# Weight checks spread over earlier groups, and the branch on their result moved into the last projection group

## The chip, the cores and the metric

The kernel runs on one core of one Trainium2 chip. The metric is device time in microseconds (us) of one execution. The engines are TensorE (PE, with its weight loads PEld), VectorE (DVE), ScalarE (ACT), GpSimd (POOL) and SyncE (SP, which issues the DMAs). Each has its own instruction stream, and they meet at semaphores.

## The reference

One block of a gated cross-attention model on x of 16 x 128 x 512 with a context of the same shape: a retention-like attention, and a feed-forward network with ternary weights.

```python
# attention: xh = layernorm(x), k = v = context; h = 4 heads of 128
scores = einsum('bshe,bthe->bhst', Q, K) / sqrt(hd);  masked = scores * Dn
A = maximum(abs(masked.sum(axis=0)), 1.0)             # summed over the batch
O = einsum('hst,bthe->bshe', A, V)
Y = (O - mean) / sqrt(var + GN_EPS) * gn_gamma + gn_beta
x = x + tanh(g_xattn) * ((relu(xh @ wg_w) * Y) @ wo_w)
# feed-forward: gate_w, up_w (1408 x 512), down_w (512 x 1408), entries -1, 0, 1
xf = layernorm(x)
x = x + tanh(g_ffn) * ((silu(xf @ gate_w.T * gate_s) * (xf @ up_w.T * up_s)) @ down_w.T * down_s)
```

## The kernel before

The 16 batch entries are worked on in 4 groups of 4 (512 tokens), in three stages. Stage A goes over the groups for scores and gate. Stage B (here the projection groups) goes over them for O, Y and the product with wo. Stage C goes over them for the feed-forward network, in 11 chunks of 128 hidden units. Products that need full precision are made from a high part (float32r) and a low part, so that one product is two or three matmuls.

**The branch.** If all feed-forward weights have empty low 16 bits, as ternary weights have, two float32r matmuls are exact; otherwise stage C needs full float32 matmuls. The kernel decides this at run time. ACT reads the low halves of each of the 11 weight chunks (`w_check`, line 638, output to a scrap tile `junk`, the sum to a column of `losum`). PE sums over the partitions with a matmul with ones (line 518), DVE takes the maximum (`loall`, line 976) and compares it with 0 (`flag`, line 980). PE loads the flag into a register (line 616) and branches: the "then" body holds all of stage C in float32, the "else" body, which these inputs take, all of stage C in float32r. Only PE branches.

**A projection group on PE** (`B_group`): blocks 0 and 1 of transposes of the normalised O (`zT_block`, line 460, four transposes each, into two PSUM banks in turn); then the O matmuls of the next group, or in the last group the second half of the last tile of the group before (`wo_tile(g - 1, 3, (2, 3))`, six matmuls); blocks 2 and 3; then the product with wo, four tiles of 12 matmuls (lines 333 to 335). In the last group the transposes of the first normalised feed-forward input (`x2T_tile`, line 488) stand before the last tile. Each transposed block goes through a chain on other engines: ACT scales it (line 714), DVE multiplies by the gate (872), ACT makes the high part (726), DVE the low part (877, semaphore `wyl_ok`). Block k of transposes waits for the low part of block k - 2, whose bank it takes.

**DVE and ACT in the last group.** DVE adds the residual (885), takes the statistics of the first feed-forward group (892, 898), and once ACT has made the square root (731) the reciprocal (902) and the normalisations (907); later the low parts for stage C (912), which the first matmul of stage C (535) waits for. ACT runs four weight checks before that square root. The groups 0 to 2 end on ACT with one check, the square root of the next group (644), and up to two more checks.

Of the kernel before, what the change touches and what calls it, by code (L numbers as in the profile page):

```python
# [43 lines left out]
ALU = mybir.AluOpType  # L44
# [4 lines left out]
H = D // P  # L49
INTER = 1408  # L50
CH = INTER // P
# [26 lines left out]
W_HOME = (104, 96, 110, 116, 122, 128, 134, 32, 38, 44, 50)  # L78
W_OF_S, W_OF_W, W_OF_O = range(1, 5), range(5, 7), range(7, CH)
W_COPIES = (range(0, 4), range(4, 8), range(8, CH))  # L80
CHECKS = ((0,), (1, 2, 3), (4, 5, 6), (7, 8, 9, 10))
FLAG_BANK = 6


def build(nc, x, ctxT, WhT, Wh, wg, wo, wffn, smalls, down_s, mask, out):
    base = -(-nc.sbuf_base // 64) * 64
    with ExitStack() as ctx:
        def at(name, offset, shape, dt=F32):
            return nc.alloc_sbuf_tensor_at(name, [P] + shape, dt, offset=base + int(offset))
# [34 lines left out]
        wo_raw = at("wo_raw", 176 * KB, [H, D])  # L124
        wo_lo = at("wo_lo", 176 * KB, [H, D], F32R)
        hd_sb = at("hd_sb", 168 * KB, [2, 2, NT], F32R)
        junk = at("junk", 140 * KB, [WROW], mybir.dt.bfloat16)
        x2n_sb = at("x2n_sb", 176 * KB, [GB, D])
        sum_sb = at("sum_sb", 176 * KB, [GB, D])
        z_sb = at("z_sb", 184 * KB, [GB, D])  # L130
# [74 lines left out]
        def bank(i):  # L205
            return ps[:, i, :]
# [123 lines left out]
        def _(pe):  # L330
# [97 lines left out]
            def ahead_of_first(g):  # L428
                return not (isinstance(g, int) and g == 0)
# [20 lines left out]
            def zT_block(g, k):  # L450
                if k == 0:
                    pe.wait_ge(z_ok, GB * (g + 1))
                if k < 2 and not ahead_of_first(g):
                    pe.wait_ge(w_ok, H * (GROUPS - 1) + k + 2)
                if k >= 2:
                    pe.wait_ge(wyl_ok, H * g + k - 1)
                elif ahead_of_first(g):
                    pe.wait_ge(wyl_ok, H * g + k - 1)
                for b in range(GB):
                    mm = pe.transpose(bank(Z_BANKS[k % 2])[:, b * S:(b + 1) * S],  # L460
                                      z_sb[:, b, k * P:(k + 1) * P], ident[:])
                mm.then_inc(zt_mm, 1)
# [16 lines left out]
            def wo_tile(g, b, blocks=range(H)):  # L479
                if blocks[0] == 0:  # L480
                    pe.wait_ge(x2_ok, GB * g + b - 1)
                for k in blocks:
                    mm = wo_part(g, b, k)
                mm.then_inc(wo_mm if blocks[-1] == H - 1 else wo_half, 1)
# [9 lines left out]
                A_group(g)  # L494
            A_group(GROUPS - 1, before_last_w=first_O)

            def B_group(g, first=False, last=False, hold=False):


                zT_block(g, 0)  # L500
                zT_block(g, 1)
                if last:
                    wo_tile(g - 1, 3, (2, 3))
                else:
                    pe.wait_ge(a_lo_ok, 1)
                    O_heads(g + 1, range(H))
                if first:
                    pe.wait_ge(wo_ok, H)
                    pe.wait_ge(w_ok, H * GROUPS)
                zT_block(g, 2)  # L510
                zT_block(g, 3)
                wo_first_tiles(g)
                wo_tile(g, 2)
                if last:
                    pe.wait_ge(ones_ok, 1)
                    pe.wait_ge(pad_ok, 1)
                    pe.wait_ge(losum_ok, CH)
                    pe.matmul(bank(FLAG_BANK)[:, 0:CH + 1], ones[:], losum[:], start=True, stop=True
                              ).then_inc(flag_mm, 1)
                    for b in range(GB):  # L520
                        pe.wait_ge(x2n_ok, b + 1)
                        x2T_tile(x2n0_sb[:, b, :], bank(O_BANK0 + b))
                wo_tile(g, 3, (0, 1) if hold else range(H))

            B_group(0, first=True)
            with pe.Fori(1, GROUPS - 2) as g:
                B_group(g)
            B_group(GROUPS - 2, hold=True)
            B_group(GROUPS - 1, last=True)

            def x_by_w(dst, x_hi, x_lo, c, cols, start, stop, short):
# [81 lines left out]
            pe.wait_ge(flag_ok, 1)  # L615
            some_low_bits = pe.value_load(flag[0:1, 0:1], min_val=0, max_val=1)
            with pe.If(some_low_bits != 0):
                C_all(short=False)
            with pe.Else():
                C_all(short=True)  # L620


        @block.scalar
        def _(act):
# [45 lines left out]
            def A_group(g, first=False, last=False):  # L670
                if first:
                    T_out(g)
                    V_out(g, 0)
                    std_group(0, 0)
                    for b in range(1, GB):
                        V_out(g, b)
                    for b in range(GB):
                        xT_out(g, b)
                else:
                    V_out(g, 0)  # L680
                    V_out(g, 1)
                    act.wait_ge(s_mm, g)
                    T_out(g)
                    xT_out(g, 0)
                    xT_out(g, 1)
                    V_out(g, 2)
                    V_out(g, 3)
                    xT_out(g, 2)
                    xT_out(g, 3)
                if not last:  # L690
                    std_group(g + 1, 0)
                for e in range(H):
                    if last and e == 1:
                        act.wait_ge(a_ok, 1)
                        nc.scalar.activation(a_hi[:], aT_sb[:], ACT.Copy).then_inc(a_hi_ok, 1)
                        act.wait_ge(wo_in, 16)
                        for k in range(H):
                            nc.scalar.activation(wo_hi[:, k, :], wo_raw[:, k, :], ACT.Copy).then_inc(wo_hi_ok, 1)
                    if last and e == 2:
                        std_group(GROUPS, 1)  # L700
                        act.wait_ge(am_ok, 1)
                        v_hi_part(1)
                    act.wait_ge(w_mm, H * g + e + 1)
                    nc.scalar.activation(wT_sb[:, e, tokens(g)], bank(W_BANKS[e]), ACT.Relu  # L704
                                         ).then_inc(w_ok, 1)
# [33 lines left out]
            for g in range(GROUPS):  # L739
                y_block(g, 0)  # L740
                y_block(g, 1)
                wy_hi_block(g, 0)
                wy_hi_block(g, 1)
                y_block(g, 2)
                y_block(g, 3)
                wy_hi_block(g, 2)
                wy_hi_block(g, 3)
                if g + 2 < GROUPS:
                    v_hi_part(g + 2)
                w_check(CHECKS[g][0])  # L750
                if g < GROUPS - 1:
                    std_group(GROUPS + g + 1, 1)
                for c in CHECKS[g][1:]:
                    w_check(c)
            std2_tiles(0, GB)
            for b in range(GB):
# [31 lines left out]
        def _(dve):  # L788
# [133 lines left out]
            dve.wait_ge(ds_in, 16)  # L922
            dve.wait_ge(tanh_ok, 1)
            nc.vector.tensor_scalar(dsg_sb[:], dsg_sb[:], tg[:, 1:2], None, ALU.mult).then_inc(dsg_ok, 1)
            def B_group(g, first=False, last=False):
                if not first and not last:
                    residual(g - 1, 3)
                wy_mul(g, 0)
                wy_mul(g, 1)
                wy_lo_block(g, 0)  # L930
                wy_lo_block(g, 1)
                if last:
                    residual(g - 1, 3)

                def stats(b):
                    if last:
                        x2_stats(0, b)
                    else:
                        O_stats(g + 1, b)
                stats(0)  # L940
                if not last:
                    stats(1)
                wy_mul(g, 2)
                wy_mul(g, 3)
                wy_lo_block(g, 2)
                wy_lo_block(g, 3)
                if last:
                    stats(1)
                stats(2)
                if last:  # L950
                    residual(g, 0)
                    stats(3)
                    x2_mean(0)
                else:
                    stats(3)
                    residual(g, 0)
                    O_mean()
                    residual(g, 1)
                    O_rstd(g + 1)
                    for b in range(GB):  # L960
                        O_norm(b)
                    residual(g, 2)

            B_group(0, first=True)
            with dve.Fori(1, GROUPS - 1) as g:
                B_group(g)
            B_group(GROUPS - 1, last=True)
            x2_rstd(1, 0, GB)
            dve.wait_ge(rstd2_ok, 1)
# [2 lines left out]
            residual(GROUPS - 1, 1)  # L972
            x2_norm(x2n0_sb, 0, 2)
            x2_norm(x2n0_sb, 0, 3)
            dve.wait_ge(flag_mm, 1)
            nc.vector.tensor_reduce(loall[:], bank(FLAG_BANK)[:, 0:CH + 1], mybir.AxisListType.X, ALU.max
                                    ).then_inc(loall_ok, 1)
            residual(GROUPS - 1, 2)
            dve.wait_ge(loall_ok, 1)
            nc.vector.tensor_scalar(flag[:], loall[:], 0.0, None, ALU.is_gt).then_inc(flag_ok, 1)  # L980
            for b in range(GB):
                x2_lo(0, b, bank(O_BANK0 + b))
            residual(GROUPS - 1, 3)
# [110 lines left out]
```

## Time and profile before

| what | us |
|---|---|
| median of 3 runs | 425.48 (424.8 to 425.57) |
| the profiled execution's own time | 425.88 |
| its span, first to last instruction | 423.7 |
| PE busy | 409.9 (97%) |
| DVE, ACT, POOL busy | 199.1, 165.0, 65.4 |

The span is 2.2 us less than the profiled execution's time. All times of the trace count from the span's start. Matmuls are pipelined: in a run of them one begins every 0.23 us and is shown with 0.39 us. The granted clock of TensorE has two levels, 2.4 GHz (1.00) and 1.2 GHz (0.50); its mean over the span is 0.996.

### The profile page before, as it was taken

To read this page: it belongs to the slowest core of one execution; us is meant where nothing else is said; L and a number is where in the kernel's file an instruction comes from. 1 tells how busy PE (TensorE), PEld (TensorE's weight loads), DVE (VectorE), ACT (ScalarE), POOL (GpSimd) and SP (SyncE) were. 2 spreads that over 40 slices of the span, in tenths; PEclk is the share of its full clock that TensorE was granted. 3 is DMA by queue.
4 is the path that set the end of the run, shared out by engine and by line. 5 is a ranking of instruction groups with operands and counts; after the bars stand their busy time and mean duration, and the time that the engine had idled before them with its cause. 6 is when DMAs were issued, how large, how long until landed. Compare 5 with 4: busy or idle time off the path is not lost.

```text
span 423.7 us, 5371 instructions
## 1 busy us (share of the span) xinstructions
PE 409.9 (97%) x1994; PEld 339.2 (80%) x1994; DVE 199.1 (47%) x368; ACT 165.0 (39%) x276; POOL 65.4 (15%) x57
## 2 busy tenths in 40 slices
PE   7999999999999988799999999999999999999993
PEld 5989898878788766688888888888888888888882
DVE  1751617037988997275235522236322246322235
ACT  4718272655657777125223222223322223222220
POOL 0470312319404000000000400000400002200002
PEclk9999999999999999999999999999999999999998
DMA  8793939164224000000000200000200000200002
GB/s 289 287 339 116 366 99 381 49 242 145 122 106 193 0 2 2 3 0 2 0 2 0 99 2 0 0 2 1 99 0 0 0 0 7 93 1 0 2 0 99
DMA packets 8116, 33.33 MB, mean 79 GB/s; under 512 B 1008, under 2 KB 1008, under 8 KB 7280
## 3 DMA queue, kind: packets, MB, share of 16 engines
q1 hardware_dynamic: 8096, 33.05, 21.0%
q8 instruction: 14, 0.23, 0.2%
q14 instruction: 6, 0.05, 0.0%
HBM read 28.85 MB, written 12.85 MB: 98 GB/s over the span
## 4 chain that ended last, share of the span: by engine, by line
PE 91%; DVE 3%; ACT 2%; DMA 1%; issue 1%; SPq 0%; DVEq 0%; ACTq 0%
PE ps L535 19%; PE ps L536 19%; PE ps L543 9%; PE ps L542 9%; PE ps L333 7%; PE ps L335 7%; PE ps L334 7%; PE ps L352 3%; PE ps L405 3%; PE ps L361 2%; PE ps L460 2%; PE ps L488 1%; ACT junk L638 1%; PE ps L373 1%; DMA ctx_sb<-in_ctxT 1%
## 5 line engine op out<-in xcount | busy, mean ns | idle before, releaser
L535 PE MATMUL ps<-x2h_sb,w_sb 128*128 128x512 f32 x352 | 137.1, 390 | 2.2 <-issue 2.2
L536 PE MATMUL ps<-x2l_sb,w_sb 128*128 128x512 f32 x352 | 137.0, 389 | 0.0
L992 DVE SCALAR_TENSOR_TENSOR ps<-ps,small,silu_sb 128x512 f32<-128x512 f32 x44 | 33.4, 759 | 119.7 <-PE ps L536 117.4
L535 PEld LDWEIGHTS ps<-x2h_sb,w_sb 128*128 128x128 f32 x352 | 66.1, 188 | 16.7 <-issue 2.6
L536 PEld LDWEIGHTS ps<-x2l_sb,w_sb 128*128 128x128 f32 x352 | 66.1, 188 | 13.6
L542 PE MATMUL ps<-w_sb,hd_sb 128*128 128x512 f32 x176 | 69.0, 392 | 0.0
L543 PE MATMUL ps<-w_sb,hd_sb 128*128 128x512 f32 x176 | 68.5, 389 | 0.0
L768 ACT ACTIVATE silu_sb<-ps,small 128x512 f32<-128x512 f32 x44 | 30.4, 690 | 87.1 <-PE ps L536 87.1
L775 ACT ACTIVATE hd_sb<-ps 128x512 fp32r<-128x512 f32 x44 | 26.4, 600 | 88.0 <-DVE ps L992 85.9
L325 POOL TENSOR_TENSOR x_sb<-sum_sb,x_sb 128x512 f32<-128x512 f32 x14 | 18.0, 1316 | 270.0 <-DVE sum_sb L1031 270.0
L995 DVE TENSOR_TENSOR hd_sb<-ps,hd_sb 128x512 fp32r<-128x512 f32 x44 | 30.4, 692 | 31.0 <-ACT hd_sb L775 31.0
L542 PEld LDWEIGHTS ps<-w_sb,hd_sb 128*128 128x128 f32 x176 | 33.1, 188 | 6.7
L543 PEld LDWEIGHTS ps<-w_sb,hd_sb 128*128 128x128 f32 x176 | 33.1, 188 | 6.6
L818 DVE TENSOR_TENSOR xTl_sb<-ps,xTh_sb 128x512 fp32r<-128x512 f32 x16 | 11.1, 692 | 39.3 <-ACT xTh_sb L668 39.2
L333 PE MATMUL ps<-xTh_sb,wg_hi 128*128 128x512 f32 x64 | 25.7, 402 | 0.0
L333 PE MATMUL ps<-wo_hi,wy_hi 128*128 128x512 f32 x64 | 25.6, 400 | 0.0
L335 PE MATMUL ps<-wo_hi,wy_lo 128*128 128x512 f32 x64 | 25.0, 391 | 0.0
L335 PE MATMUL ps<-xTh_sb,wg_lo 128*128 128x512 f32 x64 | 25.0, 390 | 0.0
L334 PE MATMUL ps<-wo_lo,wy_hi 128*128 128x512 f32 x64 | 24.9, 390 | 0.0
L334 PE MATMUL ps<-xTl_sb,wg_hi 128*128 128x512 f32 x64 | 24.9, 389 | 0.0
L303 POOL TENSOR_TENSOR ctx_lo<-ctx_sb,ctx_hi 128x512 fp32r<-128x512 f32 x12 | 17.4, 1484 | 36.1 <-DVE ctx_hi L834 36.1
L704 ACT ACTIVATE wT_sb<-ps 128x512 f32<-128x512 f32 (+1 forms) x16 | 9.6, 598 | 29.4 <-PE ps L335 29.4
(103 smaller groups left out, 510.4 us busy)
## 6 DMA issues: line engine op xcount, KB each, us to landing
w_copy<-in_wffn SPq DMA_DIRECT2D x11, 768.0 KB, 9.8
w_sb<-w_copy SPq DMA_DIRECT2D x11, 768.0 KB, 5.8
out_x<-x_sb SPq DMA_DIRECT2D x16, 256.0 KB, 2.0
x_sb<-in_x SPq DMA_DIRECT2D x3, 1024.0 KB, 13.8
ctx_sb<-in_ctxT SPq DMA_DIRECT2D x3, 1024.0 KB, 4.7
ctx_sb<-in_ctxT SPq DMA_DIRECT2D x2, 512.0 KB, 5.0
x_sb<-in_x SPq DMA_DIRECT2D x2, 512.0 KB, 6.8
wg_raw<-in_wg SPq DMA_DIRECT2D x1, 1024.0 KB, 9.1
```

Of the source, the lines that this page charges most:

```text
L325: nc.gpsimd.tensor_tensor(x_sb[:, t, :], sum_sb[:, t % GB, :], x_sb[:, t, :], ALU.add).then_inc(fin_ok, 1)
L333: pe.matmul(dst, whi, mhi, start=start, stop=False)
L334: pe.matmul(dst, whi, mlo, start=False, stop=False)
L335: return pe.matmul(dst, wlo, mhi, start=False, stop=stop)
L535: pe.matmul(dst, w_sb[c][:, cols], x_hi, start=start, stop=False)
L536: return pe.matmul(dst, w_sb[c][:, cols], x_lo, start=False, stop=stop)
L542: pe.matmul(dst, hd_hi, w_sb[c][:, 2 * D:], start=start, stop=False)
L543: return pe.matmul(dst, hd_lo, w_sb[c][:, 2 * D:], start=False, stop=stop)
L768: nc.scalar.activation(silu_sb[:, c % 2, :], bank(GU_BANKS[c % 2][0]), ACT.Silu, scale=small[:, GS0 + c:GS0 + c + 1]).then_inc(silu_ok, 1)
L775: nc.scalar.activation(hd_sb[:, c % 2, 0, :], bank(GU_BANKS[c % 2][1]), ACT.Copy).then_inc(hdh_ok, 1)
L992: nc.vector.scalar_tensor_tensor(u, u, small[:, US0 + c:US0 + c + 1], silu_sb[:, c % 2, :], ALU.mult, ALU.mult).then_inc(hd_ok, 1)
L995: nc.vector.tensor_tensor(hd_sb[:, c % 2, 1, :], u, hd_sb[:, c % 2, 0, :].bitcast(F32), ALU.subtract).then_inc(hdl_ok, 1)
```

## The change

ACT's checks are made earlier: two in the last group of stage A, three in projection group 0, four in group 1, two in group 2, none in the last. The scrap tile moves to another place, since the checks now run while its old one is in use. PE's flag sum stands in group 2, before the six matmuls that are left of it, and takes the bank of the transposes' odd blocks, so block 1 of the last group waits for DVE's reduction. DVE reduces and writes the flag in group 2, which is taken out of its loop. PE's last group is cut in two: its opening (two blocks of transposes and the six matmuls), then the wait for the flag, its load and the branch, and the rest of the group stands at the head of both bodies.

```diff
-CHECKS = ((0,), (1, 2, 3), (4, 5, 6), (7, 8, 9, 10))
-FLAG_BANK = 6
+CHECKS_A = (0, 1)
+CHECKS_B = ((2, 3, 4), (5, 6, 7, 8), (9, 10), ())
+FLAG_BANK = Z_BANKS[1]
...
-        junk = at("junk", 140 * KB, [WROW], mybir.dt.bfloat16)
+        junk = at("junk", 192 * KB, [WROW], mybir.dt.bfloat16)
...
             def zT_block(g, k):
...
+                if isinstance(g, int) and g == GROUPS - 1 and k == 1:
+                    pe.wait_ge(loall_ok, 1)
...
+            def flag_sum():
+                pe.wait_ge(ones_ok, 1)
+                pe.wait_ge(pad_ok, 1)
+                pe.wait_ge(losum_ok, CH)
+                pe.matmul(bank(FLAG_BANK)[:, 0:CH + 1], ones[:], losum[:], start=True, stop=True
+                          ).then_inc(flag_mm, 1)
+
+            def B_group(g, first=False, hold=False):
                 zT_block(g, 0)
                 zT_block(g, 1)
-                if last:
-                    wo_tile(g - 1, 3, (2, 3))
-                else:
-                    pe.wait_ge(a_lo_ok, 1)
-                    O_heads(g + 1, range(H))
+                pe.wait_ge(a_lo_ok, 1)
+                O_heads(g + 1, range(H))
...
                 wo_first_tiles(g)
                 wo_tile(g, 2)
-                if last:
-                    pe.wait_ge(ones_ok, 1)
-                    pe.wait_ge(pad_ok, 1)
-                    pe.wait_ge(losum_ok, CH)
-                    pe.matmul(bank(FLAG_BANK)[:, 0:CH + 1], ones[:], losum[:], start=True, stop=True
-                              ).then_inc(flag_mm, 1)
-                    for b in range(GB):
-                        pe.wait_ge(x2n_ok, b + 1)
-                        x2T_tile(x2n0_sb[:, b, :], bank(O_BANK0 + b))
+                if hold:
+                    flag_sum()
                 wo_tile(g, 3, (0, 1) if hold else range(H))
+
+            def B_last_opening(g):
+                zT_block(g, 0)
+                zT_block(g, 1)
+                wo_tile(g - 1, 3, (2, 3))
+
+            def B_last_rest(g):
+                zT_block(g, 2)
+                zT_block(g, 3)
+                wo_first_tiles(g)
+                wo_tile(g, 2)
+                for b in range(GB):
+                    pe.wait_ge(x2n_ok, b + 1)
+                    x2T_tile(x2n0_sb[:, b, :], bank(O_BANK0 + b))
+                wo_tile(g, 3)
...
-            B_group(GROUPS - 1, last=True)
-
+            B_last_opening(GROUPS - 1)
...
             pe.wait_ge(flag_ok, 1)
             some_low_bits = pe.value_load(flag[0:1, 0:1], min_val=0, max_val=1)
             with pe.If(some_low_bits != 0):
+                B_last_rest(GROUPS - 1)
                 C_all(short=False)
             with pe.Else():
+                B_last_rest(GROUPS - 1)
                 C_all(short=True)
...
+                        w_check(CHECKS_A[0])
+                    if last and e == 3:
+                        w_check(CHECKS_A[1])
...
-                w_check(CHECKS[g][0])
+                early = 2 if g == GROUPS - 2 else 1
+                for c in CHECKS_B[g][:early]:
+                    w_check(c)
                 if g < GROUPS - 1:
                     std_group(GROUPS + g + 1, 1)
-                for c in CHECKS[g][1:]:
+                for c in CHECKS_B[g][early:]:
                     w_check(c)
...
+                    if flag_here:
+                        dve.wait_ge(flag_mm, 1)
+                        nc.vector.tensor_reduce(loall[:], bank(FLAG_BANK)[:, 0:CH + 1], mybir.AxisListType.X,
+                                                ALU.max).then_inc(loall_ok, 1)
                     residual(g, 2)
+                    if flag_here:
+                        dve.wait_ge(loall_ok, 1)
+                        nc.vector.tensor_scalar(flag[:], loall[:], 0.0, None, ALU.is_gt).then_inc(flag_ok, 1)
...
-            with dve.Fori(1, GROUPS - 1) as g:
+            with dve.Fori(1, GROUPS - 2) as g:
                 B_group(g)
+            B_group(GROUPS - 2, flag_here=True)
             B_group(GROUPS - 1, last=True)
...
-            dve.wait_ge(flag_mm, 1)
-            nc.vector.tensor_reduce(loall[:], bank(FLAG_BANK)[:, 0:CH + 1], mybir.AxisListType.X, ALU.max
-                                    ).then_inc(loall_ok, 1)
             residual(GROUPS - 1, 2)
-            dve.wait_ge(loall_ok, 1)
-            nc.vector.tensor_scalar(flag[:], loall[:], 0.0, None, ALU.is_gt).then_inc(flag_ok, 1)
```

## Rows read from the trace of the kernel before

**Rows 1.** The page's chain of work that ended last: shares of the span by engine.
```profile
PE 91%; DVE 3%; ACT 2%; DMA 1%; issue 1%; SPq 0%; DVEq 0%; ACTq 0%
```

**Rows 2.** The list of PE's waits: us in total, times, longest.
```profile
PE ps L535 <- issue: 2.2, 1, 2.2
```

**Rows 3.** Timeline of PE, 149 to 172 us: start, length, instruction, idle before.
```profile
149.56 1.09 PE L460 MATMUL ps<-ident,z_sb 128*128 128x128 f32 x8
...
153.15 1.33 PE L460 MATMUL ps<-ident,z_sb 128*128 128x128 f32 x8 [1.10 <-DVE wy_lo L877]
154.23 0.47 PE L333 MATMUL ps<-wo_hi,wy_hi 128*128 128x512 f32 x1
...
162.37 0.39 PE L335 MATMUL ps<-wo_hi,wy_lo 128*128 128x512 f32 x1
163.46 0.36 PE L518 MATMUL ps<-losum,ones 128*128 128x12 f32 x2 [0.70 <-ACT junk L638]
...
165.93 1.11 PE L488 MATMUL ps<-ident,x2n_sb 128*128 128x128 f32 x8 [0.46 <-DVE x2n_sb L907]
166.80 0.47 PE L333 MATMUL ps<-wo_hi,wy_hi 128*128 128x512 f32 x1
...
169.42 0.39 PE L335 MATMUL ps<-wo_hi,wy_lo 128*128 128x512 f32 x1
171.96 0.50 PE L535 MATMUL ps<-x2h_sb,w_sb 128*128 128x512 f32 x1 [2.16 <-issue]
```

**Rows 4.** Timeline of ACT, 103 to 164 us.
```profile
103.65 0.60 ACT L704 ACTIVATE wT_sb<-ps 128x512 f32<-128x512 f32 x1 [2.09 <-PE ps L335]
...
142.10 1.47 ACT L638 ACTIVATE junk<-w_sb 128x1536 bf16<-128x1536 uint16 x1
...
145.44 0.30 ACT L644 ACTIVATE std<-mv,eps 128x4 f32<-128x4 f32 x1 [1.78 <-DVE mv L856]
...
163.23 0.28 ACT L731 ACTIVATE std<-l_mv,eps 128x4 f32<-128x4 f32 x1
```

**Rows 5.** The scrap tile's instructions: ns of one (min/median/max), first and last start.
```profile
L638 ACT ACTIVATE junk<-w_sb x11: 1468/1484/1486, 112.7 to 161.7; 128x1536 bf16<-128x1536 uint16 x11
L638 ACT ACTIVATION_READ_ACCUMULATOR junk<-w_sb x11: 185/188/193, 114.0 to 163.1; 128x1 f32 x11
```

**Rows 6.** Timeline of DVE, 145 to 170 us.
```profile
145.03 0.38 DVE L856 BATCH_NORM_AGGREGATE mv<-st 128x2 f32<-128x6 f32 x4
...
149.42 0.74 DVE L885 SCALAR_TENSOR_TENSOR x_sb<-ps,tg,x_sb 128x512 f32 x1
...
160.14 0.38 DVE L898 BATCH_NORM_AGGREGATE l_mv<-l_st 128x2 f32<-128x6 f32 x4
...
163.75 1.00 DVE L907 TENSOR_SCALAR x2n_sb<-x_sb,l_mv,rstd 128x512 f32<-128x512 f32 x2
...
166.24 0.17 DVE L976 TENSOR_REDUCE loall<-ps 128x1 f32<-128x12 f32 x1
...
166.98 0.15 DVE L980 TENSOR_SCALAR flag<-loall 128x1 int32<-128x1 f32 x1
167.04 2.48 DVE L912 TENSOR_TENSOR x2l_sb<-ps,x2h_sb 128x512 fp32r<-128x512 f32 x4
```

**Rows 7.** The flag's register load by PE's sequencer: ns of one, first and last start.
```profile
L616 PEldq TENSOR_LOAD <-flag x1: 489/489/489, 167.2 to 167.2; - x1
```

**Rows 8.** DMA view of 160 to 175 us in 40 slices; all of it instructions.
```profile
GB/s 0 0 0 0 22 0 0 22 0 0 0 0 0 0 0 0 0 0 0 0 0 0 0 0 0 44 0 0 0 0 0 0 0 44 0 0 0 0 0 0
```

**Rows 9.** Busy us by stretch: PE, PEld, DVE, ACT, POOL, granted clock, DMA share, GB/s.
```profile
132.00:136.00 4.00, 4.00 (x23) 3.42 (x22) 3.13 (x5) 1.79 (x3) 0.10 (x1) 1.00 0.03 10
```

**Rows 10.** The same view of the gap before stage C and of the end.
```profile
169.40:172.00 2.60, 0.44 (x3) 0.04 (x1) 0.87 (x2) 0.00 (x0) 0.00 (x0) 1.00 0.02 6
...
415.90:420.00 4.10, 1.26 (x6) 0.72 (x4) 4.07 (x6) 0.00 (x0) 2.79 (x2) 1.00 0.24 89
420.00:423.70 3.70, 0.00 (x0) 0.00 (x0) 0.62 (x1) 0.00 (x0) 0.07 (x1) 0.59 0.49 185
```

More of the change, by code:

```diff
@@ L495, in _ @@
             A_group(GROUPS - 1, before_last_w=first_O)
-            def B_group(g, first=False, last=False, hold=False):
+            def flag_sum():
[5 more added lines that the diff above has]
+            def B_group(g, first=False, hold=False):
                 zT_block(g, 0)
                 zT_block(g, 1)
-                if last:
-                    wo_tile(g - 1, 3, (2, 3))
-                else:
-                    pe.wait_ge(a_lo_ok, 1)
-                    O_heads(g + 1, range(H))
+                pe.wait_ge(a_lo_ok, 1)
+                O_heads(g + 1, range(H))
                 if first:
@@ L924, in _, with B_group @@
             nc.vector.tensor_scalar(dsg_sb[:], dsg_sb[:], tg[:, 1:2], None, ALU.mult).then_inc(dsg_ok, 1)
-            def B_group(g, first=False, last=False):
+            def B_group(g, first=False, last=False, flag_here=False):
                 if not first and not last:
```

## The prediction

> **What bounds the kernel now.** I read the chain of work first: TensorE (PE) holds 91% of it [rows 1], so only time in which PE stands still, or does work that could go elsewhere, is to be had. The list of PE's waits says where it stands still: its longest single wait in 424 us is 2.2 us before the first matmul of the feed-forward stage (line 535), and no semaphore ends it; it is "issue" [rows 2]. Third, the timeline of PE around that place, from the opening of the last projection group to the start of the feed-forward stage [rows 3]. The reader is to see four things there: 1.10 us of idle time at 153.15 before the third block of transposes (the chain ACT, DVE, ACT, DVE behind the first block); a run of 36 matmuls from 154.23 to 162.37; then the flag matmul 0.70 us late because of ACT's weight checks and the transposes late behind it; and the gap of 2.16 us up to 171.96. ACT's rows say why the transposes are late: the square root for them runs at 163.23, behind the last weight checks, of 1.48 us and a read of 0.19 us each [rows 4, 5], although the statistics that it waits for were there at 160.5 [rows 6].
>
> **What the gap of 2.16 us is.** The flag is written at 166.98 and its register load starts at 167.2 and takes 0.49 us [rows 6, 7], while PE still works through the last 12 matmuls: the sequencer runs ahead of the array. The first matmul behind the branch starts at 171.96, so from the flag instruction to the first matmul behind the branch it is 171.96 - 166.98 = 4.98 us. The operands were ready before: the four low parts start at 167.04 and take 2.48 us in all, to 169.52 [rows 6]. In the DMA view of 160 to 175 us, whose slices are 0.375 us, the queue for instructions moves data at 169.4 and again at 172.4 [rows 8]; the first transfer lies between the load and the first matmul. So I read the 4.98 us as load, jump to the far "else" body and fetch of its instructions; 2.8 us of it lie under the 12 matmuls and 2.16 us are bare. The Trainium skill ("Runtime: NRT & Kernel Launch", section Instruction fetch mechanics) says that a taken branch out of the prefetched pages forces a fetch before execution goes on; the transfer at 169.4 agrees. By that rule moving the branch moves the stall with it, and it speaks against this change.
>
> **The change, part by part.**
>
> *Weight checks moved away from the last group.* Each costs 1.48 + 0.19 = 1.67 us of ACT [rows 5], and four of them leave the last group. In their new places they lie in ACT's idle time. The least of it stands before the last gate copy, 2.09 us ahead of 103.65 [rows 4], so 0.42 us are left there; if it were missing, the copy would be late by one check. In group 2 the two checks before the square root run from 142.10 to 142.10 + 2 x 1.67 = 145.44, which is when that square root starts now [rows 4]: cost 0 to 0.1 us; I take 0. The weights are there: between 132 and 136 us the DMA engines are busy for 0.03 of the time [rows 9], so the last of them have landed before the checks of group 2 read them, and group 1 reads the two that were issued before those. Were one late there, ACT's scaling of the next group would stand behind it, and PE behind that.
>
> *Flag sum one group earlier.* PE gets there at about 147.9 (before the last six matmuls ahead of 149.56); the eleventh check ends at about 145.4. No wait, and 2.5 us of margin. The matmul itself occupies PE for 0.36 us [rows 3], at most 0.5 with the switch of type. It delays the transposes at 149.56 by 0.2 to 0.5 us; that is hidden, because PE stands still behind them anyway (below). In the old place it vanishes.
>
> *The new wait before the second block of transposes.* The reduction follows the normalisations, which end at 149.42, and takes 0.17 us [rows 6]; the second block would start at about 150.0. Cost nothing; if uncovered, 0.2 us.
>
> *Flag read and branch in the middle of the last group.* This is the cost. DVE: reduction at 149.42, then the residual, and the flag 0.74 behind the reduction (as 166.24 and 166.98 [rows 6]): flag at 150.16. PE's sequencer has to be there: behind the reduction it has 20 instructions to hand out (8 for transposes, 12 for six matmuls); now the last normalisation ends at about 166.3 and the load begins at 167.2 [rows 6, 7], with 32 handed out in between, so 20 take 0.6 us at most, to about 150.3. So the flag is last, and the first instruction behind the branch starts at 150.16 + 4.98 = 155.14. Queued behind it stand all of PE's last group, and through it ACT's and DVE's. Now that block starts at 153.15 [rows 3]: **1.99 us later**. Bounds: nothing is lost if a branch is as cheap as a loop's (below); up to 3.9 us if the sequencer doesn't run ahead here. I take 1.99, because a row shows this very branch.
>
> A little comes back: the third and fourth blocks take 1.33 us now, since the fourth waits for DVE too, against 1.09 in the opening [rows 3]. At 155.14 both low parts are long done: 0.24 us. So the matmuls run 1.99 - 0.24 = 1.75 us later: first 155.98, last of the 36 at 164.12, PE free at 164.35.
>
> *What the transposes cost then.* The statistics also shift by 1.75: the aggregation at 161.89, with the square root 0.41 behind it (as 145.03 and 145.44 [rows 4, 6]) at 162.30, as ACT is free. From square root to first normalisation it is 163.75 - 163.23 = 0.52, so 162.82; four normalisations and the residual between them take 166.24 - 163.75 = 2.49, so the last ends at 165.31 [rows 4, 6]. PE finds the first two ready at 164.35 and ends on the fourth: 165.31 + 0.09 + 0.44 (half of 166.80 - 165.93) = 165.84 [rows 3]. The last 12 matmuls take 169.42 - 166.80 + 0.23 = 2.85, so PE is free at **168.7**. DVE: residual to 165.97, four low parts in 2.48 to 168.45, and 0.1 to PE: 168.55, just in time. No branch is left there, so the feed-forward stage starts at 168.7 instead of 171.96: **3.2 us gained**. It can be set against the idle time: 2.16 + 0.70 + 0.36 and 0.8 us around the transposes go, 1.75 comes in, with 0.9 of further overlap of transposes and matmuls. After that nothing changes: the same instructions, in the same loops. The profiled execution's own time is 425.88 for a span of 423.7; 425.88 - 3.2 = 422.7. The median shown is 425.48, 0.4 lower, so I forecast 422.3.
>
> **Rivals.**
>
> 1. *The branch is nearly free (420.8).* The loops of this stage branch back too, and no other wait by issue stands among PE's [rows 2]. If the fetch were hidden here, the block would wait only for the low parts, which the flag sum makes 0.3 us later: start 153.45, and the gain is 3.2 + 1.69 - 0.24 = 4.7. Against it: this branch's own 4.98 us, and a loop's target was executed just before. The Trainium skill ("Advanced Engine Details and Errata", section Control Flow Timing) gives about 108 ns for a compare-and-branch; with that as an estimate the body would come at about 151.1, well inside the old wait. The rows show 4.98 us, and do not agree for a far target.
> 2. *The sequencer doesn't run ahead (424.2).* If the load starts only when the six matmuls are through, at about 152.3 (150.65 and six times 0.23 with a tail), instead of 150.38, 1.9 us more are lost: gain 1.3. Against it: the load at 167.2 stood in front of ten unfinished matmuls [rows 3, 7].
> 3. *A second fetch is bare too (425.3).* The second transfer comes 3.0 us behind the first [rows 8]. Were the target near the end of a fetched piece, PE would stall a second time, by up to 3.0 us, and the gain would be 0.2. Before, there was no second stall behind 171.96, and the code ahead of the target is as long as now, since what is taken out before the branch stands again in the first body.
> 4. *Slower: PE's clock falls (over 426.3).* PE will be idle from about 152.4 to 155.14, 2.7 us, longer than anywhere in this stretch now. The gap before 171.96 left the granted clock at 1.00 (2.4 GHz), but after the last matmul, at 417, it fell inside 420 to 423.7, where the mean is 0.59: at 1.2 GHz from about 420.7, 3.5 us behind [rows 10]. At half rate every us of matmuls costs half a us more; to eat 3.2 us and 0.85 more it must last for 8.1 us of matmuls. It decides only if 2.7 us of idleness suffice and the recovery is that slow.
>
> **How the numbers follow.** The forecast 0.66 (its own range, 421.5 to 423.5, from the flag's bounds and 0.3 either way in the transposes), rival 1 0.11, rival 2 0.07, rival 3 0.10, rival 4 0.06. One part in 500 of this time, 0.85 us, is about what a measurement tells from no change. Faster by more than that: forecast and rivals 1 and 2, 0.84, less 0.02 for small waits adding up: 0.82. Within it: rival 3 and these, 0.12. Slower: 0.06. The range runs from rival 1 with 0.2 to spare, 420.6, to 424.8, which takes in rival 2 and leaves out most of 3 and all of 4.
>
> **What the profile of the changed kernel would show.** Right: no weight check after 146; a gap of PE of about 2.7 us before the third block of transposes, put down to issue, with an instruction transfer at about 152.7 and the flag's load at about 150.4; the square root at about 162.3; and the feed-forward stage's first matmul directly behind the last projection matmul, near 168.7. Wrong: a load much later than 150.4 (rival 2), no gap (rival 1), two gaps (rival 3), a granted clock under 1.00 between 153 and 165 (rival 4), or PE waiting for the low parts at the start of the feed-forward stage, which my sum misses by only 0.15 us.

## The result, and the profile after

The changed kernel takes 423.59 us (median of 20 runs, 420.91 to 424.91) against 425.56 us for the kernel before (20 runs, 424.45 to 429.28): ratio 0.9935, interval 0.9916 to 0.9953, that is 2.8 us faster by the ratio and 2.0 by the medians. The forecast was 422.3 with 3.2 us gained; the time lies in the range of 420.6 to 424.8, just outside the 421.5 to 423.5 that the forecast gave for itself. The profiled execution has a span of 420.6 us. Spans of one kernel differ by up to 2.2 us (419.8 and 422.0 in the two profiles of e4's kernel below) for a reason far from the change (PE's first loads: the wait for the context is 0.8 us long before, 1.2 after, 1.5 and 2.9 in those two), so the places are compared by a stretch: **from the first transposes of the last projection group to the first feed-forward matmul**. Before, 149.56 to 171.96, 22.40 us [rows 3]; after, 149.16 to 169.03, 19.87 us: 2.53 us less.

The timeline of PE in that stretch, changed kernel (start, length, instruction, idle before):

```profile
149.16 1.04 PE L463 MATMUL ps<-ident,z_sb 128*128 128x128 f32 x8
...
151.19 0.40 PE L336 MATMUL ps<-wo_hi,wy_lo 128*128 128x512 f32 x1
154.00 1.97 PE L463 MATMUL ps<-ident,z_sb 128*128 128x128 f32 x8 [2.42 <-DVE wy_lo L896]
155.62 0.78 PE L334 MATMUL ps<-wo_hi,wy_hi 128*128 128x512 f32 x1
...
157.03 0.40 PE L334 MATMUL ps<-wo_hi,wy_hi 128*128 128x512 f32 x1
...
164.30 0.39 PE L336 MATMUL ps<-wo_hi,wy_lo 128*128 128x512 f32 x1
164.53 1.91 PE L491 MATMUL ps<-ident,x2n_sb 128*128 128x128 f32 x16
166.19 0.48 PE L334 MATMUL ps<-wo_hi,wy_hi 128*128 128x512 f32 x1
...
168.81 0.39 PE L336 MATMUL ps<-wo_hi,wy_lo 128*128 128x512 f32 x1
169.03 0.39 PE L547 MATMUL ps<-x2h_sb,w_sb 128*128 128x512 f32 x1
```

The late end of the projection is gone: the 16 transposes follow the 36 matmuls, the last 12 matmuls follow those, and the feed-forward stage follows without the gap of 2.16 us. In its place there is a gap of 2.42 us before 154.00, and the eight transposes behind it take 1.97 us, where they took 1.33 before [rows 3].

DVE, changed kernel:

```profile
148.78 0.16 DVE L983 TENSOR_REDUCE loall<-ps 128x1 f32<-128x12 f32 x1
...
149.52 0.14 DVE L988 TENSOR_SCALAR flag<-loall 128x1 int32<-128x1 f32 x1
...
151.94 1.36 DVE L896 TENSOR_TENSOR wy_lo<-ps,wy_hi 128x512 fp32r<-128x512 f32 x2
...
163.03 1.00 DVE L926 TENSOR_SCALAR x2n_sb<-x_sb,l_mv,rstd 128x512 f32<-128x512 f32 x2
```

The profile names DVE's low part as the releaser of the gap. Here it is wrong: the low part that the transposes need is the first of the two at 151.94 and done at 152.6, 1.4 us before PE starts. What came last is the branch: flag at 149.52, its load by PE's sequencer at 149.7, and in the DMA view of 145 to 160 us (slices of 0.375 us) an instruction transfer at 151.4:

```profile
L628 PEldq TENSOR_LOAD <-flag x1: 492/492/492, 149.7 to 149.7; - x1
...
GB/s 0 0 0 0 0 0 0 0 0 0 0 0 0 0 0 0 0 44 0 0 0 0 0 0 0 0 44 0 0 0 0 0 22 0 0 0 0 0 0 0
```

The view by stretches (busy us of PE, PEld, DVE, ACT, POOL, granted clock, DMA share, GB/s) shows why the transposes are slow:

```profile
150.00:153.58 3.58, 1.59 (x8) 0.98 (x6) 3.00 (x5) 2.41 (x4) 0.00 (x0) 1.00 0.02 5
153.58:156.99 3.41, 2.99 (x11) 2.76 (x12) 1.89 (x4) 1.73 (x3) 0.00 (x0) 0.50 0.02 5
156.99:165.00 8.01, 8.01 (x39) 6.62 (x38) 6.85 (x16) 1.18 (x3) 0.00 (x0) 1.00 0.01 2
```

In the gap the granted clock falls to 0.50 (1.2 GHz), and it stays there until 156.99. The Trainium skill ("TensorE: Matmul & The Clock Gate", section Part 1: The HAM clock gate (the "warmup" mystery)) has a busy array at 2.4 GHz and an idle one at 1.2 GHz; the rows agree, 1.00 while PE worked and 0.50 from 153.58 on, inside the gap. ACT's checks are where they should be: the scrap tile's instructions run from 94.8 to 143.3, against 112.7 to 161.7 [rows 5], and the gate copy and the square root of group 2 wait for nothing new:

```profile
103.35 0.60 ACT L721 ACTIVATE wT_sb<-ps 128x512 f32<-128x512 f32 x1 [0.64 <-PE ps L336]
...
144.90 0.30 ACT L658 ACTIVATE std<-mv,eps 128x4 f32<-128x4 f32 x1
...
162.49 0.30 ACT L748 ACTIVATE std<-l_mv,eps 128x4 f32<-128x4 f32 x1 [4.37 <-DVE l_mv L917]
```

### The profile page after: what moved, and what is told of

It reads as the page before. It is cut to its first block, busy times and chain, and to the rows that moved or that the text cites. A ratio compares the mean times of both kernels' runs of the same rounds, so it can differ in the third digit from the quotient of the medians.

```text
span 420.6 us, 5340 instructions
## 1 busy us (share of the span) xinstructions
PE 409.2 (97%) x1994; PEld 340.5 (81%) x1994; DVE 199.3 (47%) x368; ACT 164.8 (39%) x276; POOL 65.3 (16%) x57
## 4 chain that ended last, share of the span: by engine, by line
PE 96%; DVE 2%; DMA 1%; issue 0%; SPq 0%; ACT 0%
PE ps L548 19%; PE ps L547 19%; PE ps L554 9%; PE ps L555 9%; PE ps L334 8%; PE ps L336 8%; PE ps L335 8%; PE ps L353 3%; PE ps L406 3%; PE ps L463 2%; PE ps L362 2%; PE ps L491 2%; PE ps L374 1%; DMA ctx_sb<-in_ctxT 1%; PE ps L440 1%; DVE sum_sb L1053 1%
```

## The experiments

Theories. **Fetch**: behind the branch PE stalls until the instructions of a far target have come, wherever the branch stands. **Checks**: the gain comes from the transposes that no longer wait for the checks, and the place of the branch brings nothing. **Clock**: the idle gap makes the clock fall, and that costs time. Rivals: load and branch cost the 4.5 us by themselves; the place of the branch is what gains.

The table is worked out from each profile's timeline of PE (first transposes of the last group, third block, first feed-forward matmul) beside the timed ratio to the kernel before.

| kernel | first | third block | feed-forward | stretch, us | ratio, interval |
|---|---|---|---|---|---|
| before | 149.56 | 153.15 | 171.96 | 22.40 | 1 |
| changed | 149.16 | 154.00 | 169.03 | 19.87 | 0.9935, 0.9916 to 0.9953 |
| e1 changed, bodies swapped | 150.04 | 153.57 | 167.55 | 17.51 | 0.9888, 0.9869 to 0.9906 |
| e2 before, bodies swapped | 150.04 | 153.63 | 170.13 | 20.09 | 0.9954, 0.9938 to 0.9970 |
| e3 changed, gap filled | 149.98 | 154.82 | 168.50 | 18.52 | 0.9927, 0.9906 to 0.9947 |
| e4 changed, branch in old place | 149.23 | 152.76 | 168.03 | 18.80 | 0.9903, 0.9887 to 0.9919 |
| e5 e4, bodies swapped | 150.93 | 154.46 | 168.40 | 17.47 | 0.9880, 0.9858 to 0.9901 |
| e6 changed, near target | 149.53 | 153.06 | 167.01 | 17.48 | 0.9884, 0.9860 to 0.9908 |
| e7 before, checks alone | 148.88 | 152.47 | 168.53 | 19.65 | 0.9924, 0.9902 to 0.9946 |
| e8 changed, no branch | 150.53 | 154.06 | 168.00 | 17.47 | 0.9893, 0.9866 to 0.9920 |
| e9 changed again | 149.72 | 154.85 | 169.87 | 20.15 | 0.9958, 0.9938 to 0.9978 |
| e10 e4 again | 151.32 | 154.85 | 170.21 | 18.89 | 0.9928, 0.9904 to 0.9952 |
| e11 e3 again | 150.18 | 155.09 | 168.75 | 18.57 | 0.9930, 0.9911 to 0.9949 |

e1 to e4 ran on one chip, one after the other, and so did e5 to e7 and e8 to e11, each time beside runs of the kernel before.

### e1, the bodies swapped

```diff
-            with pe.If(some_low_bits != 0):
+            with pe.If(some_low_bits == 0):
                 B_last_rest(GROUPS - 1)
-                C_all(short=False)
+                C_all(short=True)
             with pe.Else():
                 B_last_rest(GROUPS - 1)
-                C_all(short=True)
+                C_all(short=False)
```

> The changed kernel with the two bodies in the other order: the test is flag == 0, the float32r body comes first and is fallen into, the float32 body is the far one. Theory (the stall in the last group is the fetch of a far target): no transfer of instructions between the flag's load and the body, the third block of transposes starts when the low part of the first block is done, about 0.7 to 1.0 us earlier than in the changed kernel, PE idles for some 1.5 us, the clock stays at 1.00 there, and the time is about 2 us below the changed kernel, ratio to the kernel before 0.988 to 0.991. Rival (load, compare and branch themselves take the 4.5 us): the gap and the drop of the clock stay, ratio 0.993 as the changed kernel.

PE's timeline of e1:

```profile
150.04 1.03 PE L463 MATMUL ps<-ident,z_sb 128*128 128x128 f32 x8
...
153.57 1.32 PE L463 MATMUL ps<-ident,z_sb 128*128 128x128 f32 x8 [1.12 <-DVE wy_lo L896]
...
167.55 0.39 PE L547 MATMUL ps<-x2h_sb,w_sb 128*128 128x512 f32 x1
```

The DMA view of 145 to 160 us of e1, to set beside that of the changed kernel:

```profile
GB/s 0 0 0 0 0 0 0 0 0 0 0 0 0 0 0 0 0 0 0 0 0 0 0 0 0 0 0 0 0 66 0 0 0 0 0 0 0 0 0 0
```

No transfer stands between the flag (150.4) and the body; the one at 155.9 lies under running matmuls. The gap is back at 1.12 us (1.10 before), the clock is 1.00 in the stretch, and the ratio 0.9888 lies clear of the change's. The third block comes 1.31 us earlier in the stretch than in the change, more than the 0.7 to 1.0 expected. The rival falls: load and branch alone cost PE nothing beyond the old wait. This kernel computes the same as the change and beats both kernels.

### e2, the kernel before with its bodies swapped

The same edit on the kernel before, whose bodies hold the feed-forward stage alone.

> The kernel before with nothing changed but the order of the two bodies. Theory of the far fetch: the 2.16 us in front of the feed-forward stage go nearly whole, its first matmul follows the last projection matmul, ratio 0.994 to 0.996. Rival (load and branch themselves): the gap stays, ratio 1.000.

```profile
166.41 1.11 PE L488 MATMUL ps<-ident,x2n_sb 128*128 128x128 f32 x8 [0.46 <-DVE x2n_sb L907]
...
170.13 0.42 PE L535 MATMUL ps<-x2h_sb,w_sb 128*128 128x512 f32 x1
```

The turned test and two lines in another order take 2.31 us from the stretch, and 0.46% from the time; the waits for the checks are still there. No instruction transfer stands behind the load (167.6) up to 175 us. So the 2.16 us [rows 3] are what the far target cost.

### e6, a near target

The changed kernel with `C_all(short=False)` struck from the first body.

> The changed kernel with the float32 feed-forward stage left out of the first body, which these inputs don't take: the taken branch then jumps over the rest of one projection group only. Leaves out: the feed-forward stage for weights with low bits. Theory of the far fetch (the stall is the transfer of a piece of the program that had not been asked for): the target lies in the piece that is fetched ahead in order, no stall beyond the old wait of 1.1 us, clock 1.00 there, ratio 0.988 to 0.991. Rival (any taken branch empties what was fetched): a stall of about 4.4 us behind the flag again, and ratio 0.992 to 0.995.

PE's third block, and the DMA view of 145 to 160 us:

```profile
153.06 1.32 PE L463 MATMUL ps<-ident,z_sb 128*128 128x128 f32 x8 [1.12 <-DVE wy_lo L895]
...
GB/s 0 0 0 0 0 0 0 0 0 0 0 0 0 0 0 0 0 0 44 0 0 0 0 0 0 0 0 22 0 0 0 0 0 0 0 0 0 0 0 0
```

The branch is taken, as in the change, but the stretch is 17.48 us, as in e1. A transfer stands behind the load (150.1) here too, in the slice at 151.75, but PE didn't wait for it: the transposes start 1.3 us behind it, when DVE's low part is done, while in every run with a far target the body starts 2.5 to 2.8 us behind the slice of the transfer. So it is not the taken branch by itself that stalls, but the far target; that its instructions had still to come is the reading that fits the transfers. The Trainium skill ("Runtime: NRT & Kernel Launch", section Instruction fetch mechanics) puts the stall on taken branches that leave the prefetched pages. e1, e2 and e6 agree, with 1.3 us bare in the middle of the group and 2.16 us before; what had been prefetched, and from which distance on a target is far, no run shows.

### e4 and e5, the branch in its old place

```diff
             B_last_opening(GROUPS - 1)
+            B_last_rest(GROUPS - 1)
...
             with pe.If(some_low_bits != 0):
-                B_last_rest(GROUPS - 1)
                 C_all(short=False)
             with pe.Else():
-                B_last_rest(GROUPS - 1)
                 C_all(short=True)
```

> The changed kernel with the rest of the last group put back in front of the wait for the flag, so that checks, flag sum and flag are early, and only load and branch stand in the old place. Theory by the prediction's sums: the transposes no longer wait for the checks, PE ends the projection about 2.4 us earlier than before, the load follows the last normalisation by about 0.8 us, and a fetch of 4.3 us behind it leaves a gap of about 1.5 us before the feed-forward stage; about 3 us gained against the kernel before, ratio 0.992 to 0.994, so as much as the whole change or a little more, with mean clock 0.996. Rival (moving the branch is what brings the gain, the checks little): ratio 0.996 to 0.998, with a gap of 2 us or more.

```profile
152.76 1.32 PE L463 MATMUL ps<-ident,z_sb 128*128 128x128 f32 x8 [1.12 <-DVE wy_lo L895]
...
168.03 0.50 PE L548 MATMUL ps<-x2h_sb,w_sb 128*128 128x512 f32 x1 [1.13 <-issue]
```

Without the move of the branch the change would have gained more: the stretch is 1.07 us shorter than the change's. The load runs at 163.5, 0.2 us behind the end of the last normalisation and not 0.8, and the last 12 matmuls cover all but 1.13 us of the stall, where 1.5 bare were expected. So the ratio, 0.9903, came out below the 0.992 to 0.994 expected (the repetition e10 has 1.25 us and 0.9928). e5 swaps the bodies of e4.

> Checks, flag sum and flag early as in the changed kernel, load and branch in the old place in front of the feed-forward stage, and the bodies swapped, so that the float32r body is fallen into. Theory (all that the place of the branch decides is what the fetch of the far body stalls, so without that fetch the place is worth nothing): the projection runs through to the feed-forward stage without a gap, as with the swapped bodies and the branch in the middle; ratio 0.988 to 0.990, the same as e1 within 0.2%. Rival (a branch in the middle has a use of its own, the load being off the end of the stage): ratio at least 0.0015 above e1.

17.47 us against 17.51 in e1, and 0.9880 against 0.9888: with no fetch to wait for, the place of the branch is worth nothing that shows.

### e7, the checks alone

The kernel before with `CHECKS_A`, `CHECKS_B`, their calls on ACT and the new scrap tile; everything else as before.

> The kernel before with the new schedule of the weight checks and the new scrap tile alone; flag sum, flag, load and branch in their old places. Theory (the gain of the change comes from the transposes that no longer wait for the checks): PE runs through to the last 12 matmuls, the flag is written some 3 us earlier than before, the load follows, the gap in front of the feed-forward stage is 1.1 to 1.6 us, ratio 0.990 to 0.993, as e4 or up to 0.5 us above it. Rival (the flag sum one group earlier is needed for it): ratio 0.994 or more.

```profile
161.94 0.28 PE L519 MATMUL ps<-losum,ones 128*128 128x12 f32 x2
162.08 1.94 PE L489 MATMUL ps<-ident,x2n_sb 128*128 128x128 f32 x16
...
168.53 0.50 PE L536 MATMUL ps<-x2h_sb,w_sb 128*128 128x512 f32 x1 [1.75 <-issue]
```

2.75 us of the stretch come from the schedule of the checks alone, slightly more than the whole change brings (2.53). The gap came out at 1.75 us, above the 1.1 to 1.6 expected: the load waits for the flag, which is written at 163.67, and starts at 163.8, 14.9 us into the stretch, against 14.3 in e4. The stretch is 0.85 us longer than e4's, where at most 0.5 was expected; the ratio is in the range.

### e3, the gap filled

```diff
                 wo_tile(g - 1, 3, (2, 3))
+                for _ in range(8):
+                    pe.matmul(bank(O_BANK0), wo_hi[:, 0, 0:P], wo_hi[:, 0, :], start=True, stop=True)
```

> The changed kernel with 8 matmuls of 512 columns that nobody reads, behind the opening of the last group and before the wait for the flag; they go to a bank that is free there. They leave the gap that the branch makes about 0.6 us of idle time instead of 2.4. Theory (the idle gap makes the granted clock fall, and the half clock costs about 1 us of the matmuls behind it): clock 1.00 through the last group, mean clock 0.996, the run of 36 matmuls starts 0.9 to 1.2 us earlier, time about 1 us less than the changed kernel, ratio to the kernel before 0.990 to 0.992. Rival (the clock falls for another reason, or costs nothing): ratio 0.993 or more, since 8 matmuls were added.

```profile
149.98 1.03 PE L463 MATMUL ps<-ident,z_sb 128*128 128x128 f32 x8
...
152.23 1.98 PE L528 MATMUL ps<-wo_hi 128*128 128x512 f32 x8
154.82 1.09 PE L463 MATMUL ps<-ident,z_sb 128*128 128x128 f32 x8 [0.62 <-issue]
...
168.50 0.39 PE L549 MATMUL ps<-x2h_sb,w_sb 128*128 128x512 f32 x1
```

The branch comes as late as in the change (154.82 - 149.98 = 4.84 us into the stretch, as 154.00 - 149.16), but the granted clock is 1.00 throughout, and from there to the feed-forward stage it takes 13.68 us instead of 15.03: the fall of the clock costs 1.35 us. The wait is now put down to issue, since the filling ended after the low part. By this first timing the gain was not clear of the change (0.9927 and 0.9935; the ratio lies between the 0.992 expected and the rival's 0.993), hence the repetition.

### e8 to e11, no branch, and three side by side

e8 strikes wait, load, branch and float32 body.

> The changed kernel without the wait for the flag, its load, the branch and the float32 body. Leaves out: the float32 feed-forward stage for weights with low bits. Theory (with the fetch avoided, load and branch cost PE nothing): as the swapped bodies, stretch from the opening of the last group to the feed-forward stage 17.5 us, ratio 0.987 to 0.990. Rival (load and branch still cost something on the way): at least 0.0015 below the swapped bodies.

17.47 us, the same as e1, e5 and e6 within 0.04 us: a branch that is fallen into is as good as none.

> The changed kernel itself once more, to stand beside the next two on one chip. Theory: stretch of 19.9 us, clock at 0.50 for about 3.4 us behind the branch and a mean clock of 0.993 or less in most runs, ratio 0.992 to 0.995. Rival (the fall of the clock was one execution's): stretch about 18.6 us with the clock at 1.00, ratio 0.991 or less.

> Everything of the change but the place of the branch, once more beside the change. Theory (moving the branch costs time): ratio 0.002 to 0.004 below that of the change, stretch 18.8 us, clock 1.00. Rival (the two are the same, the difference before came from two chips): within 0.0015 of each other.

> The change with the gap filled by 8 matmuls, once more beside the change. Theory (the fall of the clock costs 1.0 to 1.4 us): ratio 0.002 to 0.003 below that of the change, mean clock 0.995 or more. Rival (the fall costs little): within 0.0015.

The clock fell again in the change's own repetition, behind a gap of 2.72 us; its ratio, 0.9958, lies above the 0.992 to 0.995 expected:

```profile
150.00:154.36 4.36, 2.13 (x13) 1.54 (x11) 3.44 (x7) 2.61 (x4) 0.00 (x0) 1.00 0.02 4
154.36:157.78 3.42, 2.93 (x11) 2.74 (x12) 1.60 (x4) 1.67 (x3) 0.00 (x0) 0.50 0.02 5
```

On one chip: change 424.20 us, branch in the old place 422.49, gap filled 422.51, so 1.7 us less for either, ratios 0.0030 and 0.0028 lower, differences as expected; the intervals of the ratios still overlap, and it is the stretches (20.15 against 18.89 and 18.57) that tell the places. The mean granted clock agrees: of the change's 32 timed runs 30 have 0.993 or less, and the other two took 420.91 and 421.85 us, the shortest of the first 20; in e4 and e10 together none of 13 is so low. It is no measure of this gap alone, since the clock can be low in the first stage too, as it was in e1 (mean clock 0.994; 0.57 from 8 to 12 us) and in e11 (0.993; 0.57 there too).

## Why the prediction held, point by point

**The checks.** Right. Their new places cost nothing, the square root moved from behind them, and the transposes run through. e7 shows that this is the gain: 2.75 us of the stretch.

**Flag sum and the wait for the reduction.** Right. The transposes start 0.38 us behind the last normalisation, against 0.14 before, so 0.24 us later, at the low end of the 0.2 to 0.5 foreseen, and no gap stands before the second block. Its move has a use if the branch stays: e4 is 0.85 us of the stretch ahead of e7, 0.65 of it since the load doesn't wait for the flag.

**The stall behind the branch.** Right in kind, too long in size. I took 4.98 us from the flag instruction to the body; it was 154.00 - 149.52 = 4.48, and 4.77 in e9. The third block comes 1.31 us later than in e1 (4.84 - 3.53 us into the stretch), 1.60 in e9, where I had 1.99. I had not asked whether a load in another place would find the sequencer in the same state. From the start of the load it took 4.8 and 4.7 us in the old place (before, e7) and 4.5 and 4.6 there with the flag early (e4, e10); in the middle 4.3 in the change and e3, 4.4 in e11, and nearly 4.6 in e9. The two executions of the change differ by 0.3 us themselves, so whether the place matters to it stays open. The sign that I named for the gap was "issue"; the profile put it down to DVE's low part, and it is the time of that low part that tells it from an ordinary wait.

**The transposes and the last matmuls.** Right: 13.56 us from the third block to the feed-forward stage in the sum (168.7 - 155.14), 13.68 in e3, where from the third block on only the clock differs from the change.

**The clock.** This is the step that failed. It stood as the rival "PE's clock falls", with a chance of 0.06, and I weighed it only by whether it could eat the whole gain, so the sum held no term for it. It happened in both profiles of the change, with idle gaps of 2.42 and 2.72 us where I foresaw 2.7, and by the mean clock in nearly every timed run; it cost 1.35 us, and 1.36 between e9 and e11 (15.02 - 13.66). The row that misled me is the gap before 171.96: the clock stayed at 1.00 there [rows 10], but 2.16 us is no safe bound for a gap of 2.7. Nor does the length of a gap settle it: in the first stage the clock stood at 0.50 behind waits of 2.36 and 2.68 us for the context (e1, e11), and at 1.00 behind one of 2.89 us (e10). So a chance was due, and a price. In the stretch 19.14 us were forecast (168.7 - 149.56); 0.50 less for the shorter way from the flag to the body, 0.24 less since the transposes that open the stretch begin later behind the normalisations, 1.35 more for the clock and 0.12 for the rest make the 19.87. So half of the missing term was hidden by other errors: that the time fell in the range is in part luck, and by the medians 2.0 us were gained, not 3.2 (1.3 in e9).

**What the sum hid.** I set the gain against the idle time that goes and never asked what the branch costs in its old place once the flag is early. The move of the branch lost 1.07 us of what the checks and the flag gained (e4), and the clock is all of that loss. With the gap filled, so that the clock stays at 1.00, the branch in the middle has the shorter stretch: 18.52 against 18.80 us (e3, e4) and 18.57 against 18.89 (e11, e10). By itself the new place is worth some 0.3 us, which the timed ratios don't show (0.9927 against 0.9903, 0.9930 against 0.9928); the fall of the clock takes 1.35. **Rival 1** was wrong for this target and right for a near one: e1, e5, e6 and e8 have the 4.9 us of gain that it forecast at 4.7. Rivals 2 and 3 did not come: the load ran at 149.7, before the six matmuls began, and the second transfer, at 154.8, was covered.

## What to carry to other kernels

Put the body that is really taken right behind the test, so that it is fallen into: here that is worth 2.0 us in the kernel before and, with the checks moved, about 2 us over the change, for a turned test and two swapped lines. A branch to a far body stalled PE in both places, and at a clock of 1.00 the two came out some 0.3 us apart, the new one ahead (e3, e4, e10, e11); the new one lost because its stall joined a wait that stood there already, and behind the longer gap the clock fell. When a change opens a gap on PE, price what the clock does behind it as a term of the sum, not as an accident.

## What the runs showed of the hardware

From the start of the flag's load to the first matmul of a far body it took 4.3 to 4.8 us (eight profiles). A fallen-into or near body added nothing to the old wait of 1.1 us (e1, e6), and left no gap where no wait stood (e2, e5). In the change the granted clock was 0.50 from 153.58 on, with PE idle since 151.59, and the matmuls were slow for 3.0 us after PE had started again; in e9 it was 0.50 from 154.36 on, with PE idle since 152.13, and they were slow for 2.9 us. Gaps of 2.16, 1.75 and 1.13 us left it at 1.00 (before, e7, e4, one profile each), and so did one of 2.89 us in the first stage of e10. And the releaser that the profile names for a wait of PE can be long done: here the wait behind a branch was put down to a low part that had been done for 1.4 us.
